# A new order of instructions and loads on every engine of a cross-attention and expert kernel

**Profile.** How to read it: one execution, slowest core, us unless ns; L and a number is a source line. 1 busy time by engine, 2 the same in 40 slices (tenths; PEclk the granted TensorE clock), 3 DMA queues, 4 the chain that set the end, 5 groups by cost and what they waited for, 6 DMA issues and landing times.

```text
span 195.8 us, 3666 instructions
## 1 busy us (share of the span) xinstructions
PE 181.9 (93%) x1296; PEld 135.5 (69%) x1296; DVE 133.8 (68%) x294; ACT 111.6 (57%) x231; POOL 91.6 (47%) x149
## 2 busy tenths in 40 slices
PE   7998999799998999999999999968999998998972
PEld 7873588567384788757688685836885786887751
DVE  2973999988295189616184533995497749689994
ACT  3057537877648484459958076529732972595520
POOL 4051034530499172977353047943273798167300
PEclk9999999999999999999999999999999999999999
DMA  5999990004300910030004300000044100005348
GB/s 171 361 317 384 364 330 11 0 3 135 112 0 13 271 55 0 0 100 24 0 5 130 110 0 5 2 0 0 3 106 136 56 2 0 0 3 203 121 185 298
DMA packets 12210, 19.66 MB, mean 100 GB/s; under 512 B 2336, under 2 KB 4384, under 8 KB 12192
## 3 DMA queue, kind: packets, MB, share of 16 engines
q1 hardware_dynamic: 12192, 19.43, 29.7%
HBM read 14.70 MB, written 4.72 MB: 99 GB/s over the span
## 4 chain that ended last, share of the span: by engine, by line
PE 44%; DVE 27%; DMA 8%; POOL 6%; issue 5%; ACT 5%; SPq 4%; ACTq 0%; DVEq 0%
PE ps_r L431 28%; DMA stage<-wq_t 5%; DVE xs L1166 3%; PE ps_v L431 3%; PE ps_t L456 3%; PE ps_v L533 3%; PE ps_r L506 3%; DVE stage L1092 3%; PE ps_v L520 3%; DVE ln_st L1174 2%; POOL n_rstd L1461 2%; DVE compare L1138 2%; DVE wk L1102 2%; DVE v_sb L1077 2%; DMA wk<-rz_scratch 1%
## 5 line engine op out<-in xcount | busy, mean ns | idle before, releaser
L1441 POOL TENSOR_TENSOR attt_lo<-wk,attt_hi 128x512 fp32r<-128x512 f32 x16 | 21.0, 1319 | 13.7 <-ACT attt_hi L771 13.6
L431 PE MATMUL ps_r<-wo_hi,attt_hi 128*128 128x512 f32 x64 | 26.2, 410 | 0.4 <-ACT ps_r L806 0.3
L431 PE MATMUL ps_r<-hst_hi,wq_hi 128*128 128x512 f32 x64 | 26.2, 410 | 0.2 <-ACT stage L758 0.2
L431 PE MATMUL ps_r<-hst_hi,wq_lo 128*128 128x512 f32 x64 | 25.3, 395 | 0.0
L431 PE MATMUL ps_r<-wo_hi,attt_lo 128*128 128x512 f32 x64 | 25.3, 395 | 0.0
L431 PE MATMUL ps_r<-wo_lo,attt_hi 128*128 128x512 f32 x64 | 25.2, 394 | 0.0
L431 PE MATMUL ps_r<-hst_lo,wq_hi 128*128 128x512 f32 x64 | 25.2, 394 | 0.0
L1102 DVE TENSOR_TENSOR wk<-ps_v,wk 128x512 f32<-128x512 f32 x16 | 10.8, 686 | 17.5 <-PE ps_v L533 10.2
L1437 POOL TENSOR_TENSOR xs<-xs,beta_bc 128x512 f32<-128x512 f32 x16 | 22.4, 1403 | 0.0
L738 ACT ACTIVATE hs<-xs,ln_bias,ln_rstd 128x512 f32<-128x512 f32 x16 | 12.6, 811 | 15.5 <-POOL ln_bias L1429 15.5
L1092 DVE TENSOR_SCALAR stage<-stage,exp_max 128x1024 f32<-128x1024 f32 x16 | 15.2, 957 | 7.3 <-ACT stage L758 7.3
(11 more groups left out here) (106 smaller groups left out, 394.9 us busy)
## 6 DMA issues: line engine op xcount, KB each, us to landing
wk<-rz_scratch SPq DMA_DIRECT2D x32, 128.0 KB, 2.7
out<-xs SPq DMA_DIRECT2D x16, 256.0 KB, 2.2
xs<-x SPq DMA_DIRECT2D x3, 1024.0 KB, 6.9
wk<-wk_t SPq DMA_DIRECT2D x4, 256.0 KB, 5.0
xs<-x SPq DMA_DIRECT2D x2, 512.0 KB, 6.3
xs<-wv_t SPq DMA_DIRECT2D x1, 1024.0 KB, 7.5
stage<-wq_t SPq DMA_DIRECT2D x1, 1024.0 KB, 9.7
xs<-wo_t SPq DMA_DIRECT2D x1, 1024.0 KB, 11.3
```

The lines of the kernel that those rows point to most:

```text
L431: last = pe.matmul(dst, w, m, start=start and i == 0, stop=stop and i == n - 1, skip_group_check=unseen)
L1441: pool.tensor_tensor(attt_lo[:, :, c, :], att[:, c, :].rearrange("p (t n) -> p t n", t=NT), attt_hi[:, :, c, :].bitcast(F32), ALU.subtract ...
```

**Starting point.**

| what | before |
|---|---|
| median of three runs | 199.0 us |
| profiled execution / its span | 197.52 us / 195.8 us |
| TensorE matmul busy | 181.9 us (93%) |
| VectorE busy | 133.8 us (68%) |
| ScalarE busy | 111.6 us (57%) |
| GpSimd busy | 91.6 us (47%) |
| granted TensorE clock | 1.00 throughout |

**Computes.**

```python
# x (4, 512, 512), context (4, 64, 512); 16 heads of 32; 8 experts of 16, the best 2 of each token kept
hs = layernorm(x)
q, k, v = hs @ Wq.T + bq, ctx @ Wk.T + bk, ctx @ Wv.T + bv      # by heads
probs = softmax(clip(where(attend, clip(q @ k.T / sqrt(32), -50, 50), -10000), -50, 50))
delta = rs * ((probs @ v) @ Wo.T + bo)                          # rs: one scale
x = x + layernorm(delta) * gamma + beta
n = layernorm(x)
weights = softmax(n @ router_w.T)
gate = weights * top2_mask(weights)
x = x + sum_e gate[e] * (silu(n @ down_w[e].T) @ up_w[e].T)
```

**Modification.** No instruction is added, taken away or altered. The lists of calls of SyncE, TensorE, ScalarE, VectorE and GpSimd are reordered, and the three ring strings with them. The diff is cut to its core: the first loads, TensorE around the first batch, ScalarE's start, VectorE's start and one later part, and GpSimd's list.

```diff
 # SyncE
             x0_load(1)
-            small_load()
             wv_load()
             wq_load()
+            small_load()
+            gamma_load()
+            x1_load()
             clean_wait()
-            x1_load()
-            bv_load()
             wo_load()
             bo_load()
+            load(2)
+            bv_load()
             experts_load()
-            gamma_load()
-            load(2)
             spread(0, 0)
...
 # TensorE
             hs_transpose(1, 0)
             hs_transpose(1, 1)
             scores(0, 0)
+            expert_means()
             hs_transpose(1, 2)
-            expert_means()
             hs_transpose(1, 3)
...
 # ScalarE
             hs_norm(0, 1)
-            key_out(0)
-            key_out(1)
             hs_hi(0, 0)
...
             wq_high(2)
+            key_out(0)
+            wq_high(3)
             hs_hi(0, 2)
             hs_hi(0, 3)
+            key_out(1)
             key_out(2)
-            wq_high(3)
+            hs_norm(1, 0)
             key_out(3)
-            hs_norm(1, 0)
...
 # VectorE
             tile_stats(1, 3)
-            value_blocks(0)
-            value_blocks(1)
-            residual_scale()
             centre_wo(0)
             centre_wo(1)
+            centre_wo(2)
+            mask_limits()
             tile_stats(2, 0)
+            value_blocks(0)
+            residual_scale()
             tile_stats(2, 1)
-            tile_stats(2, 2)
-            tile_stats(2, 3)
-            scale_gamma()
+            value_blocks(1)
             hs_lo(1, 0)
...
             residual(1, 2)
-            product(2, 2)
-            gating(0, 0)
+            product(2, 3)
             clip(3, 0)
-            residual(1, 3)
             largest(0, 1)
             clip(3, 1)
-            product(2, 3)
+            gating(0, 0)
+            reciprocals(3, 0)
             clip(3, 2)
+            residual(1, 3)
+            clip(3, 3)
             gating(0, 1)
...
 # GpSimd
             att_lo(2, 0)
+            residual_powers(1, 3)
+            att_lo(2, 1)
+            x1_powers(1, 0)
+            add_beta(3, 1)
             x1_powers(1, 1)
-            att_lo(2, 1)
             att_lo(2, 2)
-            add_beta(2, 3)
             att_lo(2, 3)
+            rivals(0, 1)
             rivals(1, 0)
+            add_beta(3, 2)
+            add_beta(3, 3)
             residual_powers(2, 0)
...
             rivals(1, 1)
-            add_beta(3, 1)
-            add_beta(3, 2)
...
-            add_beta(3, 3)
-            residual_powers(3, 3)
             x1_powers(3, 1)
             x1_powers(3, 2)
-            rivals(2, 1)
             rivals(3, 0)
```

More of the change, by code:

```diff
@@ L406, in _ @@
             spread(3, 1)
-            store(0, 1)
[L408 to L414, removed]
+            store(1, 0)
+            store(0, 0)
+            store(1, 2)
+            store(1, 1)
+            store(0, 2)
+            store(1, 3)
+            store(2, 0)
+            store(0, 3)
+            store(0, 1)
             store(2, 1)
-            store(0, 2)
             store(2, 2)
@@ L618, in _ @@
             weigh(1, 0)
-            hs_transpose(2, 2)
-            hs_transpose(2, 3)
+            hs_transpose(2, 0)
+            hs_transpose(2, 1)
             project(0, 0)
             project(0, 1)
+            hs_transpose(2, 2)
             project(0, 2)
+            hs_transpose(2, 3)
             project(0, 3)
+            query(2, 0)
             x1_transpose(0, 0)
-            query(2, 0)
             query(2, 1)
-            x1_transpose(0, 1)
             sums(1, 1)
@@ L631, in _ @@
             weigh(1, 1)
+            x1_transpose(0, 1)
             query(2, 2)
+            x1_transpose(0, 2)
             query(2, 3)
-            x1_transpose(0, 2)
+            hs_transpose(3, 0)
             down(0, 0)
             scores(2, 1)
-            sums(2, 0)
[L638 to L643, removed]
+            down(0, 1)
+            hs_transpose(3, 1)
@@ L644, in _ @@
+            hs_transpose(3, 2)
+            project(1, 0)
+            project(1, 1)
+            hs_transpose(3, 3)
+            sums(2, 0)
             sums(2, 1)
-            down(0, 2)
-            hs_transpose(3, 3)
             project(1, 2)
-            x1_transpose(0, 3)
             weigh(2, 0)
             project(1, 3)
+            x1_transpose(0, 3)
             query(3, 0)
+            down(0, 2)
             query(3, 1)
+            x1_transpose(1, 0)
+            weigh(2, 1)
+            scores(3, 0)
@@ L653, in _ @@
+            x1_transpose(1, 1)
             down(0, 3)
-            scores(3, 0)
-            weigh(2, 1)
-            x1_transpose(1, 0)
             query(3, 2)
+            x1_transpose(1, 2)
             query(3, 3)
             down(1, 0)
-            x1_transpose(1, 1)
             scores(3, 1)
+            sums(3, 0)
             hid_transpose(0, 0)
-            x1_transpose(1, 2)
             down(1, 1)
             project(2, 0)
+            sums(3, 1)
+            down(1, 2)
             project(2, 1)
-            sums(3, 0)
@@ L668, in _ @@
-            sums(3, 1)
             x1_transpose(1, 3)
-            up(0, 0)
-            down(1, 2)
             project(2, 2)
             weigh(3, 0)
+            hid_transpose(0, 1)
             project(2, 3)
-            hid_transpose(0, 1)
+            down(1, 3)
+            x1_transpose(2, 0)
+            up(0, 0)
             weigh(3, 1)
+            x1_transpose(2, 1)
             up(0, 1)
-            x1_transpose(2, 0)
-            down(1, 3)
-            x1_transpose(2, 1)
             hid_transpose(1, 0)
+            up(0, 2)
@@ L682, in _ @@
             down(2, 0)
-            up(0, 2)
             up(0, 3)
+            x1_transpose(2, 2)
             down(2, 1)
-            x1_transpose(2, 2)
             project(3, 0)
+            hid_transpose(1, 1)
             project(3, 1)
-            up(1, 0)
[L690 to L695, removed]
+            project(3, 2)
+            project(3, 3)
+            x1_transpose(2, 3)
@@ L696, in _ @@
+            x1_transpose(3, 0)
+            down(2, 2)
+            up(1, 0)
+            down(2, 3)
+            x1_transpose(3, 1)
             up(1, 1)
-            down(2, 3)
+            hid_transpose(2, 0)
+            down(3, 0)
             up(1, 2)
-            hid_transpose(2, 0)
-            x1_transpose(3, 1)
             up(1, 3)
-            down(3, 0)
+            x1_transpose(3, 2)
             down(3, 1)
-            x1_transpose(3, 2)
             up(2, 0)
+            hid_transpose(2, 1)
@@ L886, in _ @@
             exp_scores(1, 0)
+            exp_scores(1, 1)
+            wo_high(2)
             att_hi(0, 1)
-            exp_scores(1, 1)
             att_hi(0, 2)
+            wo_high(3)
             query_out(1, 2)
             att_hi(0, 3)
+            hs_norm(2, 0)
             query_out(1, 3)
-            wo_high(3)
+            hs_norm(2, 1)
+            exp_scores(1, 2)
+            seed(0, 0)
+            exp_scores(1, 3)
             hs_hi(2, 0)
             hs_hi(2, 1)
-            exp_scores(1, 2)
@@ L897, in _ @@
-            seed(0, 0)
             seed(0, 1)
+            seed(0, 2)
             projected_squares(0, 0)
-            exp_scores(1, 3)
-            seed(0, 2)
+            hs_norm(2, 2)
             up_high()
+            hs_norm(2, 3)
             seed(0, 3)
-            projected_squares(0, 1)
             hs_hi(2, 2)
             hs_hi(2, 3)
+            projected_squares(0, 1)
             projected_squares(0, 2)
-            x1_out(0, 0)
             att_hi(1, 0)
             projected_squares(0, 3)
+            query_out(2, 0)
@@ L911, in _ @@
+            hs_norm(3, 0)
             x1_squares(0, 0)
+            query_out(2, 1)
             x1_squares(0, 1)
-            query_out(2, 0)
-            query_out(2, 1)
-            x1_squares(0, 2)
             exp_scores(2, 0)
+            hs_norm(3, 1)
+            x1_out(0, 0)
+            hs_norm(3, 2)
             att_hi(1, 1)
+            exp_scores(2, 1)
+            hs_norm(3, 3)
             x1_out(0, 1)
+            att_hi(1, 2)
+            x1_out(0, 2)
             query_out(2, 2)
-            exp_scores(2, 1)
@@ L921, in _ @@
-            hs_norm(3, 0)
-            att_hi(1, 2)
             query_out(2, 3)
-            hs_norm(3, 1)
-            x1_out(0, 2)
+            hs_hi(3, 0)
             att_hi(1, 3)
+            down_scaled(0, 0)
             exp_scores(2, 2)
             seed(1, 0)
-            hs_hi(3, 0)
-            down_scaled(0, 0)
-            hs_norm(3, 2)
+            x1_squares(0, 2)
             seed(1, 1)
             exp_scores(2, 3)
+            hs_hi(3, 1)
+            down_scaled(0, 1)
+            hs_hi(3, 2)
@@ L934, in _ @@
             projected_squares(1, 0)
             seed(1, 2)
-            hs_hi(3, 1)
-            hs_norm(3, 3)
-            down_scaled(0, 1)
+            seed(1, 3)
+            hs_hi(3, 3)
+            projected_squares(1, 1)
```

(233 more changed lines are left out.)

81 lines of the change are left out of this document (25 added, 56 removed), and 2 rows, old and new, of the table RING_R.

**Effect.** Change in run time: -4.0%.

The new kernel took 190.72 us (median of 4 runs, 190.05 to 192.0) against 199.09 us for the kernel before beside it: a ratio of 0.960, with a 95% interval of 0.951 to 0.969, or 8.4 us less. The profiled execution took 190.05 us with a span of 188.3 us, 7.5 us less than the span before. No instruction was added or taken away, so all of it follows from order. The clock of 1.00 in the table of the kernel before is that of its profiled execution: beside the experiments it took 197.6 us where TensorE's granted clock was 1.00 over the span (median of 12) and 199.0 us where it was 0.988 to 0.991 (median of 28), while nine of ten executions of the new kernel stood at 0.996 or more (median 190.4 us).

What follows compares the result with a forecast made beforehand. TensorE, busy 181.9 of 195.8 us, was taken to bound the kernel, so only its idle 14 us could be won. Of some 8 us named half was counted: 199.0 - 4 = 195.0 us, range 191.5 to 199.0.

Steps and rivals of the forecast that it cites:

- I count half: Last step of the sum: of some 8 us named only half was counted, 199.0 - 4 = 195 us.
- stretched work on the chain: VectorE clips, comparisons and a gate in TensorE's gaps, longer than usual: 1.0 + 1.0 + 1.1 + 1.2 + 1.0, about 5 us.
- a beta in the tail: Late in the kernel, a GpSimd addition of beta on the chain; adding last-batch betas before last residual scales saves 1.25 us.
- a transpose that waited for its bank: At 37 us TensorE waited 1.2 us for a low part whose bank a transpose needed; scores and expert means now precede it.
- the value weights: TensorE's wait for the value weights: issuing weights ahead of the small loads may bring up to 0.9 us.
- The reason given for halving: Of some 8 us named, part is hidden behind TensorE and part returns as other waits, so half counts.
- The danger named on the other side: Late biases and experts, or early betas, block a queue in two places by 2 us each: about 201 us; slower 0.14.

Runs made afterwards that it cites:

- the idle additions of two inputs: Kernel before with the seven betas early and, at their old places, unread 128x512 additions of beta and the repeated averaging tile: 199.47 us (1.002).

**Why the direction was right and the size too small.**

- The forecast was 4 us faster, and 8.4 us were measured. The mechanism was right: long GpSimd operations stretched VectorE instructions (held them until the operation was over), and TensorE then waited for these. Moving only seven additions of beta to a stretch in which GpSimd stood idle, in the kernel before, took it from 198.8 to 192.5 us. **This is the main cause: 6.4 of the 8.4 us.** Moving the expert means ahead of a transpose on TensorE as well took 0.7 to 1.1 us more (191.8 and 191.4 us on two chips), and all other moves together about 1.4 us (191.8 against 190.4 us on one chip), which was not split further.
- In the kernel before, most of it is the hold and not GpSimd's own time. With the betas moved, operations nobody reads were put at the seven old places: powers of 1.33 us brought the time to 193.9 us, additions over 512 columns of 1.29 us to 199.5 us. A comparison beside such an addition took 1.36 us, the same one beside a power 0.29. So 1.5 us are GpSimd's queue, and 5.5 us follow from VectorE being held; about 1 us of these is TensorE's clock, which was lower (0.991 over the span) in most executions with the additions.
- In the new kernel the same betas cost another way. Put back to their old places there, they took it from 190.7 to 196.3 us, but hardly any VectorE instruction on the chain was held: the chain ran through GpSimd's list (two betas and four low parts, 7.6 us), and VectorE waited 4.8 us for a beta that came late. The forecast of that run met the number by luck.
- The Trainium skill, page "SBUF — State Buffer", section "SBUF: two separate sides", calls the port pair that VectorE and GpSimd share an exclusive lock: for a VectorE operation in a two-port mode, or with two SBUF inputs while the GpSimd operation reads SBUF, whichever of the two engines "starts first gets the pair for the whole instruction; the other fully blocks". For GpSimd's additions the traces agree: residuals, comparisons and gates with two SBUF inputs were held up to 1.1 us, and the multiplication by gamma from PSUM never (at most 0.69 us in 16). Clips, with one SBUF input, were held too (1.78 against 0.75 us); whether they run in a two-port mode no run here shows. For the powers the traces differ from the page, and they decide: a power of 6 columns reads SBUF as well, and a comparison inside its 1.33 us took its usual 0.29 us.
- The step that failed is the last of the sum: "I count half". The terms named before it were about 5 us of stretched work on the chain, 1.25 us for a beta in the tail, 1.2 us for a transpose that waited for its bank and 0.9 us for the value weights, some 8 us. More than half of it came, and three things that the sum held at nothing came on top. Of the stretched work, the trace with only the betas moved shows a gate (1.20 to 0.17 us), a clip (1.78 to 0.75) and a comparison (1.36 to 0.47) freed, 3.0 us, while another clip (1.77) and another comparison (1.38) are held as before; with the beta that left the tail that is 4.2 us. The transpose gave 0.7 to 1.1 us, the value weights nothing. Not named were a held residual on the chain (1.75 to 0.75 us), the other moves (1.4 us) and TensorE's clock. That the betas' 6.4 us lie close to the 6.3 us named for the stretched work and the beta is therefore luck.
- The clock: at 1.00 over the span the kernel before took 197.6 us and the new one, at 0.996 or more, 190.4 us, so about 7.2 us are order at the same clock and 1.2 us are clock. In two profiles (the additions over 512 columns, and the betas put back in the new kernel) the clock fell to 1.2 GHz for 3.4 us after TensorE had stood idle for 2.9 and for 2.4 us, so a gap can cost more than its length. That the kernel before, where its clock was 0.988 to 0.991, lost it after its gap of 2.8 us is likely and not shown, since its one profile was taken at 1.00.
- The reason given for halving, that part would hide behind TensorE and part return as other waits, did not hold for what was freed: from 105 to 180 us TensorE in the new kernel is busy without a gap, where it had stood idle for 4.0 us. With the betas alone moved, about 5.2 us of held work and beta left the chain and the span fell by 4.8 us, both at a clock of 1.00.
- One term was not won as named. TensorE's first query starts at 23.0 us in the new kernel and at 23.2 before: the wait of 0.9 us for the value weights went, and one of 0.9 us for a context chunk took its place. It is the one term that did not lie on the chain that ended last, which ran there through the load of the query weights.
- The danger named on the other side, a queue that blocks on something now late, is real but was met by the set: the new loads alone in the kernel before took 209.0 us, since VectorE waited 5.1 us for the bias of the values; GpSimd's new list alone took 203.2 us, since TensorE waited 8.0 us for low parts. The old loads in the new kernel took 194.4 us. So neither of these two lists pays outside its set, though the two moves named first (seven betas, expert means) gain most of the 8.4 us within the old lists.

**What to carry to other kernels.**

When a VectorE instruction shows two lengths in a trace (0.28 and 1.38 us here), look at what GpSimd ran at its start. Put GpSimd's long additions where VectorE reads PSUM or waits; here seven calls moved into an idle stretch of GpSimd were worth 3%. And if a term of a sum lies on the chain that ended last, and TensorE is the limit everywhere else, do not halve it for good measure: say which term would be hidden by what, and look for other held instructions in the same gap and for what the gap does to TensorE's clock.

**What the runs showed of the hardware.**

- The hold runs both ways: GpSimd additions of usually 1.29 us took up to 1.80 us; the one of 1.80 us started 0.1 us after a clip of VectorE, which kept its usual 0.74 us.
- What GpSimd does matters more than how long: a comparison that started 0.1 us after a GpSimd operation took 0.29 us beside a power of 6 columns (1.33 us) and 1.36 us beside an addition of 512 columns (1.29 us).
- Cutting a GpSimd operation into four does not pay: four of 128 columns kept GpSimd busy for 1.9 us against 1.3 to 1.4 us for one of 512, and both kernels became slower by 4 to 7 us.
- TensorE's clock after an idle stretch: in the kernel with the idle additions of two inputs it stood idle for 2.9 us, and the clock then was at 1.2 GHz for 3.4 us; in the profiled execution of the kernel before, with a gap of 2.8 us, it stayed at 2.4 GHz. The kernel before took 197.6 us at a clock of 1.00 over the span and 199.0 us at 0.988 to 0.991.
